# Row sums of squares in a gated state-space kernel: blocks turned and added on VectorE, quarters joined by one 0/1 product

## The edit

The sum over partitions is done in other steps. VectorE turns `sqs` by blocks of 32x32 (`transpose`) and adds each block's 32 columns, which leaves 128 x 32 partial sums. TensorE multiplies these by a constant 0/1 matrix `fold`, which adds the four quarters of the partitions. VectorE multiplies the result by a 0/1 mask `own` and adds four columns to one, which gives the 128 x 8 sums; `newton` takes its input from there. GpSimd builds `fold` and `own` once at the start. The product, `newton` and the clearing of `sqs` come one unit later in a group's close (two later in the last one), and one `y_high` is moved ahead of a Silu. GpSimd's wait on the cleared `sqs` is moved ahead of its squares, as the turned blocks are kept in `ysq`.

```diff
@@ GpSimd, start
+            eng.memset(fold[:, :], 0.0).then_inc(fold_step, 1)
+            eng.memset(own[:, :, :], 1.0).then_inc(fold_step, 1)
+            for k in range(2 * NBLK - 1):
+                pool.wait_ge(fold_step, 2 + k)
+                eng.affine_select(out=fold[:, :], in_=fold[:, :], compare_op=ALU.not_equal, fill=1.0, base=(k - NBLK + 1) * BLK,
+                                  pattern=[[-1, P]], channel_multiplier=1).then_inc(fold_step, 1)
...
@@ GpSimd, pair
                 pool.wait_ge(sq_added, START + q)
+                pool.wait_ge(sqs_clear, g + 1)
                 for half in (1, 0):
...
-                pool.wait_ge(sqs_clear, g + 1)
                 eng.tensor_tensor(sqs[:, :], sqs[:, :], ysq[:, :], ALU.add).then_inc(sq_added, 1)
@@ ScalarE, close_group
                 silu(b_T, conv_no(g, PPG) + 1, 3)
+                y_high(2)
                 silu(c_T, conv_no(g, PPG) + 1)
-                for j in range(2, HH):
+                for j in range(3, HH):
                     y_high(j)
-                    if j == 4:
+                    if j == 5:
                         act.wait_ge(rs_step, g * 6 + 2)
                         eng.activation(rs[:, 2, :], rs[:, 1, :], ACT.Sqrt).then_inc(rs_root, 1)
@@ VectorE
+            def block_squares(g):
+                dve.wait_ge(sq_added, START + g * PPG + PPG)
+                eng.transpose(ysq[:, :], sqs[:, :]).then_inc(sq_blocked, 1)
+            def reduce_squares(g):
+                dve.wait_ge(sq_blocked, g + 1)
+                eng.reduce_sum(sq_part[:, :], ysq[:, :].rearrange("p (k i) -> p k i", i=BLK), axis=mybir.AxisListType.X).then_inc(sq_reduced, 1)
+            def pick_squares(g):
+                dve.wait_ge(sq_done, g + 1)
+                eng.tensor_tensor(sq_own[:, :, :], ps_y[:, 0, 0:NCH * NBLK].rearrange("p (c b) -> p c b", b=NBLK), own[:, :, :], ALU.mult).then_inc(sq_picked, 1)
+                dve.wait_ge(sq_picked, g * 2 + 1)
+                eng.reduce_sum(sq_sum[:, :], sq_own[:, :, :], axis=mybir.AxisListType.X).then_inc(sq_picked, 1)
+                dve.wait_ge(sq_picked, g * 2 + 2)
@@ VectorE, close_group
                 for j in range(2, HH):
                     y_low(j)
-                    if j == 4:
-                        dve.wait_ge(sq_done, g + 1)
-                        newton(ps_y[:, 0, 0:8], EPS, 1.0 / GROUP_CH, rs_step, rs_root, g * 6, g + 1)
+                    if j == 2:
+                        block_squares(g)
+                    if j == 3:
+                        reduce_squares(g)
+                    if j == 5:
+                        dve.wait_ge(fold_ready, 2)
+                        pick_squares(g)
+                        newton(sq_sum[:, :], EPS, 1.0 / GROUP_CH, rs_step, rs_root, g * 6, g + 1)
                         eng.memset(sqs[:, :], 0.0).then_inc(sqs_clear, 1)
                     for t in {5: (0, 1), 7: (2,), 9: (3,), 11: (4,), 13: (5,), 15: (6, 7)}.get(j, ()):
...
@@ TensorE
+            def fold_squares(g):
+                pe.wait_ge(sq_reduced, g + 1)
+                pe.wait_ge(fold_ready, 1)
+                eng.matmul(ps_y[:, 0, 0:NCH * NBLK], fold[:, :], sq_part[:, :], start=True, stop=True).then_inc(sq_done, 1)
@@ TensorE, close_group (close_last alike: before its unit 8, now before its unit 10)
-                    if j == 3:
-                        pe.wait_ge(sq_added, START + g * PPG + PPG)
+                    if j == 4:
                         pe.wait_ge(res_added, START + g * PPG + PPG + 1)
-                        for t in range(8):
-                            ins = eng.matmul(ps_y[:, 0, t:t + 1], sqs[:, t * P:(t + 1) * P], ones[:, 0:1], start=True, stop=True)
-                        ins.then_inc(sq_done, 1)
+                        fold_squares(g)
```

More of the change, by code:

```diff
@@ L35 @@
 FAR = -1e30
+BLK = 32
+NBLK = P // BLK
 SUB = 4
@@ L87, in mamba_ffn_kernel @@
         after = sb("after", [P, CH])
+        fold = sb("fold", [P, P])
+        own = sb("own", [P, NCH, NBLK])
+        sq_part = sb("sq_part", [P, NCH * NBLK])
+        sq_own = sb("sq_own", [P, NCH, NBLK])
+        sq_sum = sb("sq_sum", [P, NCH])
         dtb = sb("dtb", [P, 1])
@@ L163, in mamba_ffn_kernel @@
         sq_done, rs_step, rs_root = sem("sq_done"), sem("rs_step"), sem("rs_root")
+        fold_step, fold_ready, sq_blocked, sq_reduced, sq_picked = sem("fold_step"), sem("fold_ready"), sem("sq_blocked"), sem("sq_reduced"), sem("sq_picked")
         y_hi_ready, y_lo_ready, y_used = sem("y_hi_ready"), sem("y_lo_ready"), sem("y_used")
@@ L330, in _ @@
                               pattern=[[-1, CH]], channel_multiplier=1).then_inc(const_ready, 1)
+            eng.memset(fold[:, :], 0.0).then_inc(fold_step, 1)
[4 more added lines that the diff above has]
+                                  pattern=[[-1, P]], channel_multiplier=1).then_inc(fold_step, 1)
+            eng.affine_select(out=own[:, :, :], in_=own[:, :, :], compare_op=ALU.is_ge, fill=0.0, base=0,
+                              pattern=[[0, NCH], [-BLK, NBLK]], channel_multiplier=1).then_inc(fold_ready, 1)
+            pool.wait_ge(fold_ready, 1)
+            eng.affine_select(out=own[:, :, :], in_=own[:, :, :], compare_op=ALU.is_ge, fill=0.0, base=BLK - 1,
+                              pattern=[[0, NCH], [BLK, NBLK]], channel_multiplier=-1).then_inc(fold_ready, 1)
             def split_lo(slot, no, first=False):
@@ L558, in close_last @@
                     y_high_last(j)
-                    if j == 9:
+                    if j == 11:
                         act.wait_ge(rs_step, LAST * 6 + 2)
@@ L831, in close_last @@
                     y_low_last(j)
[L832 to L837, removed]
+                    if j == 7:
+                        dve.wait_ge(fold_ready, 2)
+                        block_squares(LAST)
+                    if j == 8:
+                        reduce_squares(LAST)
+                    if j == 11:
+                        pick_squares(LAST)
+                        newton(sq_sum[:, :], EPS, 1.0 / GROUP_CH, rs_step, rs_root, LAST * 6, LAST + 1)
+                    for t in {11: (0,), 12: (1, 2), 13: (3, 4), 14: (5,), 15: (6, 7)}.get(j, ()):
+                        add_tile(t)
             def pair(g, pp, par):
@@ L1088, in close_last @@
                 out_unit(7)
-                pe.wait_ge(sq_added, START + done)
-                for t in range(8):
-                    ins = eng.matmul(ps_y[:, 0, t:t + 1], sqs[:, t * P:(t + 1) * P], ones[:, 0:1], start=True, stop=True)
-                ins.then_inc(sq_done, 1)
                 for j in range(8, HH):
+                    if j == 10:
+                        fold_squares(LAST)
                     if UNITS[j] == (7, 0):
```

## What the kernel has to compute

```python
zxbcdt = hidden_states @ in_proj_w.T
...
y = y * jax.nn.silu(gate)
yg = y.reshape(b, l, G, GROUP_SIZE)            # G = 8, GROUP_SIZE = 1024
var = jnp.mean(yg * yg, axis=-1, keepdims=True)
y = (yg * jax.lax.rsqrt(var + EPS)).reshape(b, l, DIN) * norm_w
return y @ out_proj_w.T
```

## Baseline

| what | value |
|---|---|
| median of three runs | 1641.17 us |
| the profiled execution's own time | 1641.51 us |
| its span in the trace | 1639.8 us |
| TensorE products busy (PE) | 1609.1 us, 98% of the span |
| VectorE (DVE) / ScalarE (ACT) / GpSimd (POOL) busy | 75% / 61% / 49% |
| share of PE in the chain that ended last | 93% |
| granted TensorE clock, mean | 0.997 |
| longest waits of PE on another engine | 18.8 us and 6.0 us, once each, at the start |

### Profiler output for the unedited kernel

How to read it: one execution, slowest core, us unless ns; L and a number is a source line. 1 busy time by engine, 2 the same in 40 slices (tenths; PEclk the granted TensorE clock), 3 DMA queues, 4 the chain that set the end, 5 groups by cost and what they waited for, 6 DMA issues and landing times.

```text
span 1639.8 us, 33244 instructions
## 1 busy us (share of the span) xinstructions
PE 1609.1 (98%) x9852; PEld 1365.6 (83%) x9852; DVE 1231.1 (75%) x2231; ACT 998.6 (61%) x1971; POOL 799.0 (49%) x503
## 2 busy tenths in 40 slices
PE   4999999999999999999999999999999999999999
PEld 3788888888888888888888888888888888888887
DVE  6678874888758886688857888488874888658873
ACT  4367752777437773477636776367753777447762
POOL 4536660566405763176613676047650567306652
PEclk9999999999999999999999999999999999999999
DMA  7243421343304442044212342124330434203421
GB/s 191 93 119 104 126 60 33 90 116 102 82 12 105 111 102 61 22 123 113 84 48 62 102 122 58 46 70 132 104 85 0 111 101 119 61 23 106 125 59 52
DMA packets 95750, 140.85 MB, mean 86 GB/s; under 512 B 35696, under 2 KB 35824, under 8 KB 95600
## 3 DMA queue, kind: packets, MB, share of 16 engines
q1 hardware_dynamic: 94144, 138.37, 31.7%
q10 hardware_dynamic: 1584, 2.20, 0.4%
HBM read 135.18 MB, written 5.34 MB: 86 GB/s over the span
## 4 chain that ended last, share of the span: by engine, by line
PE 93%; DVE 2%; DMA 1%; issue 1%; ACT 1%; SPq 0%; POOL 0%; ACTq 0%; DVEq 0%; POOLq 0%
PE ps L967 47%; PE ps L1186 16%; PE ps L1153 7%; PE ps L1142 6%; PE ps L1129 6%; PE ps L1111 4%; PE ps L1073 3%; PE ps L1018 1%; DVE xc L701 1%; PE ps L986 1%; DMA rows<-inverse_scales 1%; PE ps L1171 1%; PE ps L977 0%; DMA acc<-x_dram 0%; ACT xc L454 0%
## 5 line engine op out<-in xcount | busy, mean ns | idle before, releaser
L338 POOL TENSOR_TENSOR w_lo<-w_raw,w_hi 128x512 fp32r<-128x512 f32 x145 | 185.3, 1280 | 687.1 <-ACT w_hi L450 653.4
L967 PE MATMUL ps<-xn_hi,w_hi 128*128 128x512 f32 x1160 | 472.4, 407 | 6.0 <-POOL w_lo L338 6.0
L967 PE MATMUL ps<-xn_hi,w_lo 128*128 128x512 f32 x1160 | 454.3, 392 | 0.0
L967 PE MATMUL ps<-xn_lo,w_hi 128*128 128x512 f32 x1160 | 453.0, 390 | 0.0
L578 ACT ACTIVATE ps<-rows,vec 128x128 f32<-128x128 f32 x1024 | 309.0, 354 | 81.4 <-DVE ys L902 47.6
L967 PEld LDWEIGHTS ps<-xn_hi,w_lo 128*128 128x128 f32 x1160 | 218.3, 188 | 48.3
L967 PEld LDWEIGHTS ps<-xn_hi,w_hi 128*128 128x128 f32 x1160 | 219.1, 189 | 46.3 <-issue 7.6
L967 PEld LDWEIGHTS ps<-xn_lo,w_hi 128*128 128x128 f32 x1160 | 219.4, 189 | 39.3
L913 DVE TENSOR_TENSOR y_lo<-ys,y_hi 128x512 fp32r<-128x512 f32 x112 | 90.5, 813 | 155.1 <-ACT y_hi L628 155.1
L628 ACT ACTIVATE y_hi<-ys 128x512 fp32r<-128x512 f32 x112 | 69.8, 629 | 203.1 <-PE ps L1186 203.1
L701 DVE SCALAR_TENSOR_TENSOR xc<-ps,cpar,xc 128x511 f32<-128x511 f32 (+2 forms) x234 | 174.9, 748 | 8.5 <-ACT xc L454 3.0
(11 more groups left out here) (141 smaller groups left out, 2467.5 us busy)
## 6 DMA issues: line engine op xcount, KB each, us to landing
w_raw<-w_in_dram SPq DMA_DIRECT2D x145, 256.0 KB, 3.4
yoff<-exp_cumsum SPq DMA_DIRECT2D x128, 224.0 KB, 3.6
rows<-cumsum_rows SPq DMA_DIRECT2D x64, 256.0 KB, 3.8
wo_raw<-w_out_dram SPq DMA_DIRECT2D x64, 256.0 KB, 2.7
rows<-cumsum_rows SPq DMA_DIRECT2D x64, 192.0 KB, 3.9
rows<-cumsum_rows SPq DMA_DIRECT2D x64, 128.0 KB, 3.9
rows<-cumsum_rows SPq DMA_DIRECT2D x64, 64.0 KB, 4.2
pair_vectors<-ys SPq DMA_DIRECT2D x1, 2112.0 KB, 7.4
```

Source lines behind the costliest of these rows:

```text
L338: eng.tensor_tensor(w_lo[slot][:, :], w_raw[slot][:, :], w_hi[slot][:, :].bitcast(F32), ALU.subtract).then_inc(lo_ready[slot], 1)
L967: ins = eng.matmul(dst[:, h, :], w[slot][:, kt * P:(kt + 1) * P], a[:, kt, h * HALF:(h + 1) * HALF], start=(kt == 0 and n == 0), stop=(kt ...
```

## Expected

TensorE was taken to bound the kernel in a group's close; 14 us from the products plus 2 at unit 2 minus 9 at unit 6 gave a gain of 7 us: 1634 us, range 1626 to 1639 us.

## Measured

Run time went down by 0.54%.

The changed kernel takes 1632.11 us (median of five runs, 1631.46 to 1632.66) against 1641.17 us; the ratio is 0.9946, 95% interval 0.9935 to 0.9957. That is 9.06 us less. The profiled execution's span went from 1639.8 to 1630.4 us.

A forecast was written before the change was run, and what follows sets the result against it.

The forecast's parts named there:

- the eight products are time that nothing hides: In a group's close, between two units: eight products with ones, one batch of 16 entries holding TensorE for 1.99 us.
- One product costs 0.25 us: In place of the eight products: two entries, estimated 0.25 us, so 1.7 us go in each of eight closes, 14 us.
- The moved y_high takes away the wait before unit 2: With y_high(2) ahead of the Silu, y_lo is ready in time; about 0.3 us real delay, 2 us over seven closes.
- The turn and the first addition fill gaps: On VectorE before the product is due: both lie in gaps of 2 us, and TensorE should not wait for them.
- the forecast way to a slower kernel: Turn and first addition take several times a pass of 1024 columns; TensorE waits over 3 us more every close, about 1650 us.
- unit 6 waits 1.3 us: VectorE's 4.65 us after y_low(5) bring y_lo(6) at about 7.0 us, wanted at 5.7 us; 9 us lost over seven closes.
- The forecast gave 1626 us without this wait: Case in which the wait at unit 6 does not arise: the time is 1626 us.
- Last close: The last close has no clearing and one tile addition between y_low(5) and y_low(6), so nothing is lost in it.
- GpSimd's constants: At the kernel's start: GpSimd's constants fall into its idle start; no size was given.

## Afterwards

### Why the prediction was right

A group's close cuts the output projection into 16 units of 12 products; for unit j ScalarE makes y_hi (y_high(j) in its list), VectorE y_lo (y_low(j)), and then TensorE multiplies. In the runs below that change one thing, the rest is the changed kernel, which took 1632.55 us beside them.

The main cause of the gain of 9.06 us is on TensorE, which was busy for 98% of the span: one product of 32 columns in place of eight products of one column holds it for 0.24 us instead of 1.80 us, in each of eight closes, 12.5 us. About half of it, 6.5 us, is given back in a new wait of 0.93 us in each of seven closes, and 2.9 us come from a different part of the change, the y_high(2) that was moved ahead of a Silu. 12.5 - 6.5 + 2.9 = 8.9 us.

- *TensorE bounds the closes, and the eight products are time that nothing hides.* Right. With the eight products put back and the rest of the new order kept, the kernel took 1638.51 us against 1632.55 us. That is 6.0 us and not 12.5 us, because the new wait goes away with them.
- *One product costs 0.25 us, so 1.7 us go in each close, 14 us in all.* The cost of the one was right (0.24 us). The batch of eight was sized a little too large: 1.99 us is the duration of its 16 loads, the last of which ends at 246.78 us, after the next unit's first product has begun (246.73 us); by the distances of the products around it, it cost 1.80 us. So 12.5 us. Between 1 and 32 columns the cost here goes by the entry, not by the column: 1.80 us for 16 entries of one column, 0.24 us for two of 32, each time 0.11 to 0.12 us. The Trainium skill, "TensorE: Matmul & The Clock Gate", "Back-to-back issue gap", says that in a stream of loads and products both set the spacing, and its section "LDWEIGHTS (loading the stationary operand)" puts a load of P columns of weights at P/1.2 ns whatever the rows, by which 128 columns take an estimated 107 ns. The 0.11 to 0.12 us of an entry agree with that within 12%. The floor of about 25 ns that the first of the two sections gives for an isolated product of 1 to 64 columns does not show here, where each product brings its own weights.
- *The moved y_high takes away the wait before unit 2, 0.3 us in each of seven closes, 2 us.* Right in kind: with it put back the wait returned and the kernel took 1635.01 us, 2.5 us more by the medians (3.1 us by the spans). The size was too small; by the distances of the products the wait had cost 0.41 us, 2.9 us in all, as the first product after a wait is slower to be followed (its successor starts 0.34 us after it, where the pace is 0.23 us).
- *The turn and the first addition fill gaps in VectorE's list and TensorE does not wait for them.* Right: 1.23 us and 1.21 us, done 2.8 us ahead of the product. With that the forecast way to a slower kernel, 1650 us if they took several times a pass, does not arise. The Trainium skill, "VectorE: DVE Perf Modes", "Rules for kernel authors", calls `tensor_reduce` the slowest operation of that engine and, for a hot path, suggests restructuring. In these rows it is not slower than the turn of the same 1024 columns (1.21 against 1.23 us), and it is not on the path.
- *Between y_low(5) and y_low(6) VectorE now has the pick (the mask and the second addition), newton, the clearing and two tile additions to do, and unit 6 waits 1.3 us in each of seven closes, 9 us.* Right in place, mechanism and number of times. The mis-sized term is this one: it cost 0.93 us a close, 6.5 us. The forecast added durations, 4.65 us (with newton at 1.55 us, which by its own rows is 1.53 us); rows on VectorE overlap by some 0.1 us at three places, the two additions took 1.29 and not 1.41 us, and from the end of y_low(5) at 248.58 us to the start of y_low(6) at 252.78 us it was 4.20 us. y_low(5) also ended 1.55 us after the product's start, not 1.7 us. With only the clearing moved one unit later the wait was gone from all seven closes and the kernel took 1624.87 us, 7.7 us less by the medians (6.4 us by the spans of two single executions, 6.7 us by the distance from close to close). The forecast gave 1626 us without this wait; its own terms, 14 and 2 us, make 1625 us.
- *The wait could be due to the later place of newton and the clearing by itself.* It is not: in the run with the eight products put back, newton and the clearing stay in their later place, and no wait shows. The list on VectorE is the same length but for the pick, while TensorE arrives 1.56 us later. The wait is the shorter product and the longer list together.
- *Last close: no clearing there, so nothing is lost.* Right. From the end of the seventh close to the last tile's addition the trace is 1.6 us shorter, the 1.56 us of the products.
- *GpSimd's constants fall into its idle start.* Nothing speaks against it: the first close begins at 236.39 us without them and from 236.04 to 236.91 us in the five executions with them.

The sum came out at 7 us instead of 8.9 us, because the loss at unit 6 was put 2.5 us too high and the gain at unit 2 0.9 us too low, while the products' gain was put 1.5 us too high. These errors partly cancel, and that the sum is off by only 1.9 us is in part luck. Which terms there are, where they stand and how often they come was foreseen.

### What to carry to other kernels

Here an entry of a product with few columns, with its load of weights, cost 0.11 to 0.12 us whether it had 1 column or 32; where TensorE is the bound, a reduction that turns many of them into one is worth nearly their whole time (1.56 of 1.80 us), even at 2.4 us of VectorE, as long as that lies in gaps and is done before it is due. Then read the list of the engine that feeds TensorE between two of its hand-overs, for what was slack against the old pace becomes a wait against the new one, and here moving one clearing of 0.91 us, for which no engine shows a wait, by one unit was worth another 7.7 us by the medians (size such a list by the distances of the starts, not by the sum of the durations).

### What the runs showed of the hardware that was not expected

In these rows a wait of TensorE cost neither of the two idle times that the profile gives for it. Before unit 6 the product's row says 0.66 us and the load's row 1.08 us; by the starts of the products around it 0.93 us were lost.

```profile
253.52 0.19 PEld L1231 LDWEIGHTS ps<-wo_hi,y_hi 128*128 128x128 f32 x1 [1.08 <-DVE y_lo L954]
```

Before unit 2, in the kernel before, the load's row says 0.55 us and the loss was 0.41 us. In both, the first product after the wait lasts 0.50 us instead of 0.39 us, and the next follows it after 0.34 us instead of 0.23 us. The load's row says 0.14 to 0.15 us too much in both places; as one wait went and the other came, this cancels in the change of the distance from close to close (1.05 us), and the runs that take one wait at a time decide. With the wait before unit 2 brought back that distance grew by 0.44 us (the wait is 0.41 us by the starts of the products, 0.55 us by the load's idle time). With the wait before unit 6 taken away it fell by 0.96 us, nearer to 0.93 us than to 1.08 or 0.66 us.
